# Graph attention layer: score columns late for six tiles, three searches between the folds, 27 tiles searched per 20 projected

**Profiler page.** One profiled execution on the slowest core, in us unless ns is written; L12 is line 12 of the kernel. 1 busy time (PEld: TensorE's weight loads), 2 busy tenths in 40 slices (PEclk: granted clock), 3 DMA queues, 4 the chain that ended last, 5 costly groups with the idle time before them and its releaser, 6 DMA issues. The chain is left out here.

```text
span 1127.5 us, 16670 instructions
## 1 busy us (share of the span) xinstructions
PE 997.5 (88%) x6482; PEld 673.3 (60%) x6482; DVE 881.2 (78%) x1200; ACT 423.3 (38%) x524; POOL 767.7 (68%) x509
## 2 busy tenths in 40 slices
PE   4999999799999870893699999999999999997993
PEld 2466666566666540893555566666665667765751
DVE  5976874777777811994878899999999999987932
ACT  5145563655565112002133443443333333322252
POOL 7838969999996174003755688888888777776232
PEclk9999999899999895897699999999999999999997
DMA  8539898888989975994987899999999999998242
GB/s 345 179 125 351 319 391 321 320 323 321 336 334 318 320 225 123 275 256 149 366 278 223 271 298 287 335 342 311 311 341 306 363 328 365 327 361 256 56 113 93
DMA packets 117486, 317.43 MB, mean 282 GB/s; under 512 B 11141, under 2 KB 61317, under 8 KB 113312
## 3 DMA queue, kind: packets, MB, share of 16 engines
q0 software_dynamic: 49376, 171.59, 46.0%
q1 hardware_dynamic: 57200, 109.91, 30.1%
q10 hardware_dynamic: 10832, 34.87, 8.0%
HBM read 272.04 MB, written 51.97 MB: 287 GB/s over the span
## 5 line engine op out<-in xcount | busy, mean ns | idle before, releaser
L929 POOL DMA_INDIRECT near<-seq_scratch,rec x271 | 289.7, 1069 | 115.6 <-issue 74.7
L1044 DVE TENSOR_TENSOR near<-near,weight_ps 128x2048 f32<-128x2048 f32 (+1 forms) x163 | 307.5, 1921 | 1.1
L252 POOL TENSOR_TENSOR adj_in<-adj_in,number 128x4096 f32<-128x4096 f32 x32 | 283.3, 8918 | 31.8 <-DMA adj_in<-in_adj_dram 31.7
L1218 PE MATMUL accT<-identf,near 128*128 128x128 f32 x1760 | 235.6, 279 | 41.5 <-DVE near L1044 40.7
L1218 PEld LDWEIGHTS accT<-identf,near 128*128 128x128 f32 x1760 | 210.5, 144 | 90.2 <-DVE near L1044 49.0
L528 PE MATMUL seq_ps<-w_hi,xT_hi 128*128 128x352 f16 (+1 forms) x736 | 230.4, 322 | 7.5 <-DVE w_lo L328 7.2
L528 PE MATMUL seq_ps<-w_lo,xT_hi 128*128 128x352 f16 (+1 forms) x736 | 230.1, 321 | 0.0
L1246 PE MATMUL z_ps<-w_out_hi,hT_hi 128*128 128x512 f16 x512 | 194.0, 379 | 0.0
L1246 PE MATMUL z_ps<-w_out_lo,hT_hi 128*128 128x512 f16 x512 | 194.0, 379 | 0.0
L355 DVE MAX8 cand<-adj_in 128x8 f32<-128x1024 f32 x128 | 147.3, 1212 | 22.0 <-POOL adj_in L252 21.7
L531 PE MATMUL seq_ps<-w_hi,xT_lo 128*128 128x352 f16 (+1 forms) x736 | 157.3, 321 | 0.0
(11 more groups left out here) (190 smaller groups left out, 1145.9 us busy)
## 6 DMA issues: line engine op xcount, KB each, us to landing
adj_in<-in_adj_dram SPq DMA_DIRECT2D x32, 2048.0 KB, 9.5
seq_scratch<-blank SPq DMA_DIRECT2D x32, 520.0 KB, 11.9
xin<-in_x_dram ACTq DMA_DIRECT2D x32, 512.0 KB, 9.6
near<-seq_scratch SPq DMA_DIRECT2D x8, 2048.0 KB, 11.3
seq_scratch<-seq ACTq DMA_DIRECT2D x28, 520.0 KB, 8.7
near<-seq_scratch,rec POOLq DMA_INDIRECT x271, 6.8
stage<-in_L_gnn_W_seq_dram SPq DMA_DIRECT2D x8, 512.0 KB, 10.8
stage<-in_L_gnn_W_out_dram SPq DMA_DIRECT2D x1, 4096.0 KB, 25.3
```

The costliest lines, as they stand in the source:

```text
L252: pool.tensor_tensor(adj_in[:, t % ADJS, :], adj_in[:, t % ADJS, :], number[:, :], ALU.mult).then_inc(is_numbered, 1)
L929: pool.indirect_dma_start(near[:, n % RING, :], None, seq_d, bass.IndirectOffsetOnAxis(ap=rec[:, TILES[i], s:s + 1].bitcast(U32), axis=0), ...
L1044: dve.tensor_tensor(rows, rows, weight[:, i % 2, s:s + count, :].rearrange("p s (h o) -> p s h o", o=1).broadcast_to([P, count, HEADS, DH] ...
L1218: mm = pe.matmul(accT[:, par, c, :], near[:, ring(i, u[0]), c * P:(c + 1) * P], identf[:, :], start=(j == 0 and c % 4 == 0), stop=(j == le ...
```

**Timings so far.**

- median of 3 runs: 1126.86 us (1126.12 to 1129.14)
- the profiled execution: 1129.21 us, span 1127.5 us
- PE busy: 997.5 us (88%)
- DVE busy: 881.2 us (78%)
- ACT busy: 423.3 us (38%)
- POOL busy: 767.7 us (68%)
- DMA: 317.43 MB, mean 282 GB/s
- first stage ends (first work of the next on POOL): 436.45 us

**Computes.**

```python
seq = (x @ W_seq).reshape(N, H, DH)
score1 = einsum('nhd,d->hn', seq, a1)
score2 = einsum('nhd,d->hn', seq, a2)
scores = leaky_relu(score1[:, :, None] + score2[:, None, :], 0.2)
scores = scores + (1.0 - adj)[None, :, :] * -65500.0
attn = softmax(scores, axis=-1)
hidden = einsum('hij,jhd->ihd', attn, seq).reshape(N, D)
out = layernorm(x + elu(hidden @ W_out + b_out))
```

**Patch.**

`LATE` goes from 4 to 6 and `TURNED` from 5 to 7. To make room, `product` becomes a view of the last turned buffer, so the copy into it (turned tile 6) waits for the folds. The first three searches, their row sums and the copies of turned tiles 4 and 5 move in among the folds. `found` becomes 27 tiles in 20, so the last search falls in iteration 25 in place of 27; the count of keys moves from projection 28 to 26, and stands two eighths before its end in place of four. The late scores of six tiles share four banks.

```diff
--- before.py
+++ after.py
@@ -73,8 +73,9 @@
                           N, D, NT, KT, ROW)
 
 
-LATE = 4
-TURNED = 5
+LATE = 6
+TURNED = 7
+FOLDED = {3: (2, 3), 4: (3, 6), 5: (6, 8)}
 
 
 def project_search_sort(nc, x, adj, w_seq, a1, a2, w_out, seq_d, rec_d, stage, identf, ones, powers, max_s2, ctrl,
@@ -94,11 +95,14 @@
 
     def found(p):
 
-        return min(NT, 13 * (p - LATE) // 10 + 1) if p > LATE else 0
+        return min(NT, 27 * (p - 3) // 20 + 1) if p > LATE else p - 3
 
     def late_ps(t):
 
-        return seq_ps[:, LATE % 2, t, 0:2 * HEADS] if t < 3 else seq_ps[:, 1 - LATE % 2, 2, 0:2 * HEADS]
+        first = t // 4 * 2 * HEADS
+        return seq_ps[:, 1 - LATE % 2 if t % 4 == 3 else LATE % 2, min(t % 4, 2), first:first + 2 * HEADS]
+
+    LATE_ORDER = sorted(range(LATE), key=lambda t: (t % 4, t))
 
     LAST = next(p for p in range(NT) if found(p + 1) == NT)
 
@@ -114,13 +118,14 @@
 
         w = stage[:, :, :]
         avec = sb("avec", [P, 2, DH], F32)
-        product = sb("product", [P, HEADS, DH], F32)
         blank = sb("blank", [P, ROW // 4], F32)
         xin = sb("xin", [P, 2, D], F32)
         w_hi = sb("w_hi", [P, KT, SEQ], F16)
         w_lo = sb("w_lo", [P, KT, SEQ], F16)
-        xT_hi = sb("xT_hi", [P, TURNED, KT, P], F16)
-        xT_lo = sb("xT_lo", [P, TURNED, KT, P], F16)
+        xT = sb("xT", [P, TURNED, 2, KT, P], F16)
+        xT_hi, xT_lo = xT[:, :, 0, :, :], xT[:, :, 1, :, :]
+        product = xT[:, TURNED - 1, :, :, :].rearrange("p s k i -> p (s k i)").bitcast(F32).rearrange(
+            "p (h d) -> p h d", h=HEADS)
         adj_in = sb("adj_in", [P, ADJS, N], F32)
         number = sb("number", [P, N], F32)
         unused = sb("unused", [P, N], BF16)
@@ -272,7 +277,7 @@
             pool.wait_ge(ranked, 1)
             for t in range(NT):
                 if t < LATE:
-                    pool.wait_ge(late_copied, t + 1)
+                    pool.wait_ge(late_copied, LATE)
                 else:
                     pool.wait_ge(seq_copied, t + 1)
                 pool.indirect_dma_start(rec_d, bass.IndirectOffsetOnAxis(ap=rank_u[:, t:t + 1], axis=0),
@@ -471,14 +476,19 @@
                 add_products(k)
                 if k == 3:
                     copy_xT(2)
-            for k in range(KT):
+            for k in range(2):
                 fold(k)
-                if k == 3:
-                    copy_xT(3)
-            dve.wait_ge(wa_high, 1)
-            dve.scalar_tensor_tensor(w_lo[:, :, D:SEQ], wa.rearrange("p k s h -> p k (s h)"), W_LIFT,
-                                     w_hi[:, :, D:SEQ], ALU.mult, ALU.subtract).then_inc(wa_split, 1)
-            for p in range(3, NT):
+            copy_xT(3)
+            for p in range(3, LATE):
+                search(p - 3)
+                for k in range(*FOLDED[p]):
+                    fold(k)
+                if p == LATE - 1:
+                    dve.wait_ge(wa_high, 1)
+                    dve.scalar_tensor_tensor(w_lo[:, :, D:SEQ], wa.rearrange("p k s h -> p k (s h)"), W_LIFT,
+                                             w_hi[:, :, D:SEQ], ALU.mult, ALU.subtract).then_inc(wa_split, 1)
+                copy_xT(p + 1)
+            for p in range(LATE, NT):
                 if p + 1 < NT:
                     copy_xT(p + 1)
                 for t in range(found(p), found(p + 1)):
@@ -556,9 +566,9 @@
             turn(1)
             for t in range(NT):
                 if t == LAST + 1:
-                    project(t, 0, KT // 2)
+                    project(t, 0, KT - 2)
                     count_keys()
-                    project(t, KT // 2, KT)
+                    project(t, KT - 2, KT)
                 else:
                     if t == LAST + 2:
                         pe.wait_ge(place_read, 1)
@@ -566,7 +576,7 @@
                 if t == LATE - 1:
                     pe.wait_ge(wa_split, 1)
                     pe.wait_ge(seq_copied, LATE - 1)
-                    for u in range(LATE):
+                    for u in LATE_ORDER:
                         late_scores(u)
                 if t + 2 < NT:
                     turn(t + 2)
@@ -589,6 +599,8 @@
                 act.wait_ge(x_turned, t + 1)
                 if t + 2 < NT:
                     load_x(t + 2)
+                if t == TURNED - 1:
+                    act.wait_ge(a_sum_own, KT)
                 if t >= TURNED:
                     act.wait_ge(seq_done, t - TURNED + 1)
                 act.copy(xT_hi[:, buf, :, :].rearrange("p (b k) i -> p b k i", b=2), xT_ps[:, :, :, :]).then_inc(xT_high, 1)
@@ -618,10 +630,11 @@
                     act.dma_start(seq_d[t * P:(t + 1) * P, :], seq[:, par, 0:ROW]).then_inc(seq_out[par], 16)
 
             def evacuate_late(t):
-                act.wait_ge(late_done, t + 1)
+                same_bank = [n for n, u in enumerate(LATE_ORDER) if u % 4 == t % 4]
+                act.wait_ge(late_done, same_bank[-1] + 1)
                 act.activation(s1_s2[:, t, :], late_ps(t),
                                ACT.Copy, scale=1.0 / W_LIFT).then_inc(late_copied, 1)
-                act.wait_ge(late_copied, t + 1)
+                act.wait_ge(late_copied, LATE_ORDER.index(t) + 1)
                 act.dma_start(seq_d[t * P:(t + 1) * P, D:ROW], s2[:, t, :]).then_inc(late_out, 16)
 
             load_x(0)
@@ -642,17 +655,17 @@
             high(3)
             evacuate(2)
             act.wait_ge(a_sum, KT)
-            act.wait_ge(a_sum_own, KT)
-            act.activation(w_hi[:, :, D:SEQ], wa.rearrange("p k s h -> p k (s h)"), ACT.Copy,
-                           scale=W_LIFT).then_inc(wa_high, 1)
             for p in range(3, NT):
                 if p + 1 < NT:
                     high(p + 1)
                 for t in range(found(p), found(p + 1)):
                     add_up(t)
+                if p == LATE - 1:
+                    act.activation(w_hi[:, :, D:SEQ], wa.rearrange("p k s h -> p k (s h)"), ACT.Copy,
+                                   scale=W_LIFT).then_inc(wa_high, 1)
                 evacuate(p)
                 if p == LATE - 1:
-                    for t in range(LATE):
+                    for t in LATE_ORDER:
                         evacuate_late(t)
             act.wait_ge(step, marks["shifted"])
             act.activation(powers[:, :, 0, :], powers[:, :, 1, :], ACT.Exp).then_inc(max_turned, 1)
```

**Effect.** The edit hardly moved the run time (+0.49%).

The changed kernel takes 1132.67 us (median of 5 runs, 1131.16 to 1135.26), the kernel before 1126.86 us in the same runs; the ratio is 1.0049, with a 95% interval of 1.0033 to 1.0065. It is slower by about 5.5 us. The two profiled executions took 1129.21 and 1135.26 us, 2.4 and 2.6 us above these medians, so their traces can be compared with each other.

What follows compares the result with a forecast made beforehand. It took TensorE, with five tiles behind the key count, to end the first stage: next stage at 439 against 436.45 us. That +2.6 us on 1126.9, and a little for the clock, gave 1130.0 us, range 1123.5 to 1135.

Steps and rivals of the forecast that it cites:

- slower as the likeliest of three outcomes: Whole kernel: slower by over 0.3% at chance 0.43, within 0.3% at 0.37, faster by over 0.3% at 0.2.
- TensorE takes over the end of the first stage: First stage's end: TensorE owes five tiles behind the key count, not three, and ends at 431.6 us, before 414.4.
- TensorE ends at 431.6 us, the next stage starts at 439: First stage's end: keys at 368.6, then TensorE's tiles; evacuation 1.3 us and 6.1 us more give 439, against 436.45.
- 57 do five tiles: TensorE behind projection 26: five tiles take 57 us, from three measured at 34.0 us, 11.3 each.
- The last numbering comes 3 us earlier: GpSimd's numbering in the first stage: gain estimated at 3 us at the last numbering, which ended at 356.1 before.
- The gain of the early loads is given back by tile 6: Early numbering: tile 6 stays near 114 us, and most of the 20.5 us idle returns as later gaps.
- Only 2.6 us at the end of the stage, and a little for the clock: Sum: +2.6 us on 1126.9, plus a little for the clock after a longer wait at the count: 1130.
- The strongest way to the other side: First stage: earlier loads pull numbering forward 10 us or more, stage ends by 432, 1122 us; faster had chance 0.2.

**Why the prediction was right.**

It said 1130.0 us with a range of 1123.5 to 1135, and slower as the likeliest of three outcomes; 1132.67 was measured. The main cause is that TensorE, with more work left behind the count of keys, took over the end of the first stage: 9.9 us more between the last numbering and the next stage, of which an earlier numbering gave back 2.2 us.

- *TensorE takes over the end of the first stage, because five projections stand behind the key count in place of three.* Right. From the last numbering to the next stage it was 80.4 us before and 90.3 us after. With the last two projections cut to two of their eight input slices it was 79.0 us, and the kernel took 1122.1 us. With the new count and search rate alone, put into the kernel before, it was 89.9 us. With the old count and rate put back into the changed kernel it was 80.8 us; that kernel still took 1132.1 us, because the earlier numbering went with the rate (its last numbering ended 5.0 us later than the changed kernel's). In its trace the stage ends 4.6 us earlier than in the changed kernel's, but its median is only 0.6 us lower: the trace of the changed kernel is of an execution 2.6 us above its median, and the rest is spread that no run explains.
- *TensorE ends at 431.6 us, the next stage starts at 439.* The mechanism was right and the size too small: 436.1 and 444.1 us. The keys ended at 368.0 (368.6 foreseen), projection 26 took 5.8 us more (6 foreseen), but the five tiles took 62.3 us where "57 do five tiles" was written. That term is the mis-sized one. It left out that VectorE's copy of turned tile 28 stands behind the ranks and records, so that tile 28 took 16.7 us: TensorE waited 3.2 us and then ran partly at the lower clock (granted clock 0.87 over the next 12.8 us). With that one copy moved into the ranks, tile 28 took 11.6 us and the kernel 1128.1 us. In the kernel before, a copy stood behind the ranks and records too and ended 0.2 us before TensorE needed it; what removed that slack is that the count moved from four eighths to two eighths before the end of its projection (argued from the rows, no run has the count in projection 26 at four eighths). From the evacuation of the last tile to the last scatter it took another 0.6 us more than foreseen.
- *The last numbering comes 3 us earlier.* Right by size (353.8 in place of 356.1, 2.2 us), wrong by cause, and so by luck. The prediction took it for what is left of the earlier loads. The faster search rate alone, put into the kernel before, brought the end of the numbering to 350.9 us, and the late scores of six tiles and the searches among the folds alone brought it to 358.8: the rate gives some 5 us and the early part takes some 3. These sizes are from single traces, and three kernels that are alike up to there differ by 1.9 us; that the early part costs time is clear of that, with medians of 1132.1 against 1126.8 us.
- *The gain of the early loads is given back by tile 6, because the row sum of tile 2 stands behind the copy of turned tile 6.* The gain was given back, and more: tile 6 was numbered from 117.2 us in place of 114.7. The link named held tile 5 only. With that row sum first, tile 5 was numbered from 93.7 us in place of 103.6, but tile 6 started at 115.0 us, no earlier than in another kernel without this edit (114.6). With search 3 and its row sum also ahead of turned tile 7 it started at 110.1, and the kernel took 1126.5 us. Search 3 had waited for turned tile 7, which comes behind the late scores of six tiles, and had ended at 109.2 us; in the kernel before it ended at 105.1.
- *Only 2.6 us at the end of the stage, and a little for the clock.* It was 7.7 us, of which the second stage seems to have given back 1.7. The second stages of the seven kernels that do all the work take 688.5 to 691.4 us, so this is no more than their spread, and no cause is claimed for it.
- *The strongest way to the other side: the early loads pull the numbering forward by 10 us.* It did not happen here. The kernel with search 3 moved shows what it is worth: its numbering ended 6.9 us before that of the changed kernel and its stage 8.6 us before, and its median is 6.2 us lower.

**What to carry to other kernels.**

A stage that ends on a chain through several engines has a chain for each, and moving a joint earlier (here the count) helps only until another chain is last: add up what each engine still owes behind the joint. When an early start is bought with instructions on engines that take theirs strictly in order, follow the freed buffer one use further: here tiles 3 and 4 were numbered 16 and 13 us early, but tile 6 waited for a search behind a copy behind late work. And a long block of small steps on one engine (here 17 us of ranks and records) should be cut where another engine's feed is due.

**What the runs showed of the hardware.**

The last 21 numberings of 128x4096 fp32 on GpSimd took 185.7 to 185.8 us in all eight traces, 8.84 us each, with no gap for a transfer, whatever the other engines did. The Trainium skill, "GPSIMD Engine Reference", section 3.1, has about 2.6 cycles for each element of a two-input operation, and its section 1 a clock of 1.2 GHz; by that one of them would be an estimated 8.87 us, and the traces agree with 8.84. So it is this engine and not the transfers that sets the pace from tile 11 to the last.

Loading adjacency tile 11 took 19.2 to 20.4 us from issue to the start of its numbering in the eight traces, with the 4 MB of `w_out` issued 8.3 to 10.4 us before it, against about 8 us for tile 3 of the changed kernel in the idle stretch of the start (from the row sum that ends at 63.9 us to its numbering at 71.8); GpSimd waited 6.2 to 10.6 us for it in each kernel. No run leaves `w_out` out, so how much of that is its doing is not shown.

TensorE waited for turned tile 28 in five kernels. After waits of 2.54 and 2.59 us the evacuation of tile 28 came 14.3 and 14.4 us after that of tile 27; after waits of 2.86, 3.22 and 3.58 us it took 16.3, 16.7 and 17.1 us. The windows view of the kernel with search 3 first (wait of 2.54 us) and of the one with rate and count alone (2.86 us), the granted clock third from the end:

```profile
382.30:396.00 13.70, 13.70 (x97) 9.40 (x96) 1.22 (x1) 3.05 (x4) 10.35 (x12) 1.00 1.08 307
```

```profile
386.20:399.00 12.80, 12.80 (x78) 8.08 (x77) 1.23 (x1) 1.27 (x3) 9.75 (x11) 0.87 1.08 312
```

The 0.3 us more of waiting went with 2.0 us more for the tile: the engine came back at the full 2.4 GHz in one and spent part of the stretch at 1.2 GHz in the other.
